# A transformer layer with eight experts on one core: the tile plan is cut by five ages of rows, and the last layernorm's pieces move among the tiles

## The chip, the core and the metric

The kernel runs on one core of a Trainium2 chip. The core has a matrix engine (TensorE, PE in the profile), a vector engine (VectorE, DVE), an activation engine (ScalarE, ACT), GpSimd (POOL), a queue engine that issues most transfers (SyncE, SP) and 16 DMA engines. The metric is the device time of one execution in microseconds. A shorter time is better.

## What is computed

Four batches of 1024 tokens with 256 features pass through one attention block and one mixture of experts, each followed by a residual sum and a layernorm.

```python
x = _layernorm(x + attention(x))          # 16 heads, causal, scores clipped to +-80
x = _layernorm(x + experts(x))
# experts: probs = softmax(x @ Wg); the two largest of 8 are kept per token
#   y = relu(xs @ W1[e] + b1[e]) @ W2[e] + b2[e], weighed by its probability,
#   and the two results of a token are added
```

## The kernel before

The attention is done batch by batch. A batch has 96 units (`u` from 0 to 95) of two heads and one tile of 128 keys; for each, PE makes the scores (`qk`), ACT takes the exponential, DVE clips it (`clip`, L1160), POOL masks the diagonal ones (`mask`, L1410) and PE multiplies by the values (`pv`), six units behind `qk`. The rest of the work of a batch, its output projection (`wo`), its first layernorm and its routing, is placed at fixed units of the next batch (`PLAN`, `NORM_AT`, `ROUTE_AT`, `POS_AT`). So in the last batch, b = 3, DVE handles the rows of batch 2: it takes the four `wo` results at units 5, 9, 15 and 17 (L1047 to L1055), normalizes from unit 20 on (L1152), and has the position of every row at unit 59. POOL then sends each row to its expert's region in memory (`scatter`, L1429).

The experts work on tiles of 128 rows. Every expert has a region in `expert_in_scratch`, rows arrive in it in the order of the batches, and each region is cut into tiles. Together there are never more than `MOE_TILES` = 71 tiles, and 71 are always run. A table (`table`) says for each tile which expert's weights and which rows to read. Its first `SECOND` = 41 entries are made by nine plan stages at units 60, 63, ... 84 of batch 3, from the counts of three batches; the other 30 by nine more stages behind tiles 13 to 21 (`plan_stage`, each of its steps followed by a wait for itself). The first tiles are run while the last batch's rows are still being finished (`TAIL`, an order written out by hand for all engines).

A tile n is one `turn(n)` on every engine. PE transposes the rows of tile n+1 (L806), does the up product of tile n (L819) and the down product of tile n-1 (L831). DVE makes destinations of tile n, weighs tile n-1 (`expert_out`, L1328 and L1332), and POOL stores it with an indirect DMA (`send_rows`, L1456). SP loads the rows of tile n (L500) once tile n-6 has been weighed, so SP's n is some six tiles ahead of PE's; expert weights (L508) are loaded eight tiles ahead of that.

The last layernorm works on 16 pieces of 256 tokens. SP loads a piece (`piece_in`, two DMAs, L536 and L537, 256 KB each), DVE adds the two halves and takes the statistics (`stats_of`, L1339 to L1347), POOL makes the reciprocal root (`rstds_of`, L1466 and L1469), DVE the shift (`shift_of`, L1353), ACT scales (`piece_done`, L976) and SP stores (`piece_out`, L543). A piece may be loaded only when all tiles with rows of its tokens have been stored (`all_stored`). Before the change the tiles come in three ages: 0 to 40 whole tiles of the first three batches, up to `THIRD` = 55 all that is left of these, and then the last batch's. So the twelve pieces of the first three batches are loaded at SP's n = 62 to 70, behind `all_stored(55)`; nine of them (`EARLY`) have their statistics taken in DVE's turns 60 to 69. The four pieces of batch 3 are loaded behind `all_stored(71)`. Each engine works in the order in which its instructions stand, so a step that is late holds all that follows on its engine.

Of the kernel before, what the change touches and what calls it, by code (L numbers as in the profile page):

```python
# [24 lines left out]
ALU = mybir.AluOpType  # L25
# [31 lines left out]
TAIL_TILES = 24  # L57
# [9 lines left out]
LAST_BEHIND = 7  # L67
# [41 lines left out]
PLAN_AT, PLAN_EVERY, PLAN_STAGES = 60, 3, 9  # L109
LAST_JOBS = {3 * PER_G + 16: ("at", 0), 3 * PER_G + 18: ("at", 1)}  # L110
# [70 lines left out]
TAIL += [step for k in range(PLAN_STAGES) for step in (("tile", 13 + k), ("plan", k))]  # L181
TAIL += [("tile", n) for n in range(13 + PLAN_STAGES, TAIL_TILES)]
# [52 lines left out]
def layer(nc, x, w_dq, w_uq, w_qr, w_dkv, w_uk, w_uv, w_kr, w_o, wg, w1, b1, w2, b2,  # L235
          c_ident, c_sel, c_rope, c_rope_q, c_tri, c_iota, out):
    ctx = ExitStack()
    with ctx:
# [36 lines left out]
        plan = sb("plan", [P, MOE_TILES * (E + 3) + (E + 1) * (TOKENS // P) + 11 * E + ROW])  # L275
# [116 lines left out]
        cmp = piece(0, NT, E)  # L392
# [3 lines left out]
        n_tiles, ends, starts, row_shift, done = (piece(NT * (E + 3) + (E + 1) * NTHR + i * 2 * E, 2 * E) for i in range(5))  # L396
        zero_rows = piece(NT * (E + 3) + (E + 1) * NTHR + 11 * E, ROW)
        ceils = piece(NT * (E + 3) + (E + 1) * NTHR + 10 * E, E)
# [50 lines left out]
        with nc.Block() as block:  # L449
            @block.sync  # L450
            def _(sp):
# [99 lines left out]
                for n in range(4, MOE_TILES):  # L551
# [6 lines left out]
                    ahead = min(W1_AHEAD, W1_AHEAD - 4 + max(0, (n - TAIL_TILES) // 4))  # L558
# [11 lines left out]
                    if n == LOADS_AT[0]:  # L570
                        all_stored(THIRD)
# [433 lines left out]
            def _(dve):  # L1005
# [156 lines left out]
                def body(b, late, nxt):  # L1162
                    for u in range(NU):
# [31 lines left out]
                        if b == B - 1 and PLAN_AT <= u < PLAN_AT + PLAN_STAGES * PLAN_EVERY and (u - PLAN_AT) % PLAN_EVERY == 0:  # L1195
                            plan_stage((u - PLAN_AT) // PLAN_EVERY, False)
# [9 lines left out]
                def plan_stage(stage, second):  # L1206

                    lo, hi = (SECOND, NT) if second else (0, SECOND)
                    n, counts = hi - lo, load[:, 0, :]
                    lists = 2 if second else 1  # L1210
                    kinds = lists * E
                    by_size, by_kind = [P, E, NTHR], [P, n, kinds]
                    te, ru, rr, r128 = tile_expert[:, lo:hi], tile_u[:, 0:n], tile_r[:, 0:n], t128[:, 0:n]
                    some = plan[:, 0:n * kinds].rearrange("p (a b) -> p a b", a=n)
                    size, end, start, shift_, base = (v[:, 0:kinds] for v in (n_tiles, ends, starts, row_shift, done))
                    end2 = end.rearrange("p (l e) -> p l e", l=lists)
                    if stage == 0:
                        for l in range(lists):
                            plan_step(nc.vector.tensor_scalar(row_shift[:, l * E:(l + 1) * E], iota[:, 0:E], float(REGION),
                                                              None, ALU.mult))  # L1220
                        if second:
                            nc.vector.tensor_tensor(tail_row[:], counts, row_shift[:, 0:E], ALU.add).then_inc(tails_ready, 1)
                        else:
                            nc.vector.memset(zero_rows, 0.0).then_inc(s_zero_rows, 1)
                            plan_step(nc.vector.tensor_scalar(thr, iota[:, 0:NTHR], float(P), None, ALU.mult))
                    elif stage == 1:
                        plan_step(nc.vector.tensor_tensor(over, counts.unsqueeze(2).to_broadcast(by_size),
                                                          thr.unsqueeze(1).to_broadcast(by_size), ALU.is_gt))
                        if second:
                            plan_step(nc.vector.tensor_reduce(size[:, E:2 * E], over, AX.X, ALU.add))  # L1230
                            plan_step(nc.vector.tensor_tensor(size[:, E:2 * E], size[:, E:2 * E], ceils, ALU.subtract))
                            plan_step(nc.vector.tensor_tensor(size[:, 0:E], ceils, base[:, 0:E], ALU.subtract))
                        else:
                            plan_step(nc.vector.tensor_reduce(ceils, over, AX.X, ALU.add))
                            plan_step(nc.vector.tensor_tensor(over, counts.unsqueeze(2).to_broadcast(by_size),
                                                              thr.unsqueeze(1).to_broadcast(by_size), ALU.is_ge))
                            plan_step(nc.vector.tensor_reduce(size, over, AX.X, ALU.add))
                            plan_step(nc.vector.tensor_scalar(size, size, -1.0, None, ALU.add))
# [133 lines left out]
                for kind, n in TAIL:  # L1372
# [14 lines left out]
                    elif kind == "plan":  # L1387
                        plan_stage(n, True)
                    elif kind == "tile":
                        turn(n)  # L1390
# [152 lines left out]
```

## Time and profile before

| | us |
|---|---|
| median of 3 runs | 808.22 (806.85 to 808.53) |
| the profiled execution | 809.46 |
| its span in the trace | 807.7 |
| PE busy | 750.1 (93%) |
| DVE busy | 503.8 (62%) |
| ACT busy | 465.9 (58%) |
| POOL busy | 278.9 (35%) |
| DMA queue of SP and ACT, share of 16 engines | 30.4% |

The span is the time from the first to the last recorded event; 1.76 us of the profiled execution lie outside it. An engine's busy time is an average over stages with different limits, so it says little of the end of the kernel, where PE has nothing left to do.

### The profile page before, as it was taken

The numbers are of one execution on the slowest core, as the hardware profiler recorded it, in microseconds if no ns is written. First come the engines' busy times: TensorE is split into PE (matmuls) and PEld (weight loads), VectorE is DVE, ScalarE is ACT, GpSimd is POOL, SyncE is SP. The second block draws the span as 40 slices with busy tenths as digits, with TensorE's granted clock in tenths as the row PEclk, the third lists the DMA queues.
The fourth block names the chain that finished last, engine by engine and source line by source line (L and its number), as shares of the span: only waits on it lengthen the run. The fifth ranks groups of instructions, "written<-read, shape, count | busy, mean of one in ns | idle before, by whom it ended". The sixth has DMA issues, their size and how long they took to land.

```text
span 807.7 us, 18837 instructions
## 1 busy us (share of the span) xinstructions
PE 750.1 (93%) x5787; PEld 432.6 (54%) x5787; DVE 503.8 (62%) x1502; ACT 465.9 (58%) x881; POOL 278.9 (35%) x444
## 2 busy tenths in 40 slices
PE   6898999999999999999999888999999999999970
PEld 3322333433333433333433223889999999999970
DVE  1575665687776677866777897547663333333675
ACT  2668658657767667677567577343344343433544
POOL 2132131131266131256231267123554222222454
PEclk9999999999999999999999999999999999999995
DMA  6001900000013000011100012866889877778846
GB/s 167 1 2 30 336 2 2 1 1 15 17 44 115 25 2 2 27 40 68 53 1 2 2 47 75 295 209 193 249 281 288 273 234 221 211 211 270 262 148 228
DMA packets 61761, 93.89 MB, mean 116 GB/s; under 512 B 10272, under 2 KB 32640, under 8 KB 61536
## 3 DMA queue, kind: packets, MB, share of 16 engines
q1 hardware_dynamic: 53792, 73.74, 30.4%
q0 software_dynamic: 6480, 17.83, 5.8%
q10 hardware_dynamic: 1392, 1.12, 0.5%
q8 instruction: 49, 0.80, 0.4%
q14 instruction: 48, 0.39, 0.1%
HBM read 69.45 MB, written 23.22 MB: 115 GB/s over the span
## 4 chain that ended last, share of the span: by engine, by line
PE 76%; DVE 8%; ACT 5%; issue 5%; POOL 2%; DMA 2%; SPq 1%; DVEq 0%; ACTq 0%; POOLq 0%
PE scores L733 16%; PE scores L819 14%; PE scores L831 14%; PE acc L753 12%; ACT p_sb L867 4%; PE scores L665 4%; PE misc L682 3%; DVE p_sb L1160 2%; PE misc L659 2%; PE scores L806 2%; PE misc L670 2%; PE misc L639 1%; POOL expert_in_scratch L1429 1%; PE misc L634 1%; DVE fst L1343 1%
## 5 line engine op out<-in xcount | busy, mean ns | idle before, releaser
L867 ACT ACTIVATE p_sb<-scores 128x1024 f32<-128x1024 f32 (+3 forms) x384 | 295.2, 816 | 139.8 <-PE scores L733 139.7
L1160 DVE TENSOR_SCALAR p_sb<-p_sb 128x1024 f32<-128x1024 f32 (+3 forms) x384 | 228.6, 609 | 99.3 <-ACT p_sb L867 95.9
L1410 POOL TENSOR_SCALAR_AFFINE_SELECT p_sb<-p_sb 128x256 f32<-128x256 f32 x256 | 111.4, 449 | 295.6 <-DVE p_sb L1160 295.4
L733 PE MATMUL scores<-heads 32*128 32x512 f32 (+3 forms) x1536 | 178.1, 532 | 22.2 <-ACT p_sb L867 19.1
L753 PE MATMUL acc<-p_sb,v_aug 128*17 128x512 f32 (+3 forms) x1536 | 161.0, 491 | 0.2 <-POOL p_sb L1410 0.2
L968 ACT ACTIVATE x_t<-scores,b_t 128x128 f32<-128x128 f32 x284 | 81.3, 368 | 103.3 <-PE scores L819 102.7
L831 PE MATMUL scores<-w_sb,x_t 128*128 x568 | 134.2, 379 | 0.0
L1456 POOL DMA_INDIRECT expert_out_scratch<-x_in,dest x71 | 70.1, 987 | 175.4 <-DVE dest L1321 107.5
L733 PEld LDWEIGHTS scores<-heads 32*128 32x128 f32 x1536 | 62.0, 183 | 102.1 <-ACT p_sb L867 66.6
L831 PEld LDWEIGHTS scores<-w_sb,x_t 128*128 128x128 f32 x568 | 102.5, 190 | 11.1
L1328 DVE TENSOR_TENSOR x_t<-scores,b_sb 128x256 f32<-128x256 f32 x71 | 30.2, 425 | 122.7 <-PE scores L831 115.6
L753 PEld LDWEIGHTS acc<-p_sb,v_aug 128*17 128x17 f32 x1536 | 25.6, 95 | 104.6 <-issue 66.4
L1429 POOL DMA_INDIRECT expert_in_scratch<-z,pos x64 | 68.0, 1063 | 37.0 <-DVE pos L1145 20.0
L959 ACT COPY x_t<-scores 128x256 f32<-128x256 f32 x71 | 26.5, 373 | 46.1 <-PE scores L806 46.1
L819 PE MATMUL scores<-x_t,w_sb 128*128 128x128 f32 x384 | 47.0, 275 | 0.2 <-DMA w_sb<-in_L_ffn_W_dram 0.2
L819 PEld LDWEIGHTS scores<-x_t,w_sb 128*128 128x128 f32 x384 | 44.8, 192 | 0.6 <-issue 0.4
L819 PE MATMUL scores<-x_t,heads 128*128 128x128 f32 x368 | 44.8, 275 | 0.0
L819 PEld LDWEIGHTS scores<-x_t,heads 128*128 128x128 f32 x368 | 43.0, 192 | 0.1
L665 PE MATMUL scores<-latent,wup 64*128 64x512 f32 x128 | 36.1, 641 | 0.0
L682 PE MATMUL misc<-wo,attn_t 128*128 128x256 f32 x120 | 29.8, 391 | 0.3 <-DVE z L1047 0.3
L1025 DVE TENSOR_TENSOR heads<-scores,rope 128x512 f32<-128x512 f32 x32 | 22.1, 689 | 12.2 <-PE scores L665 11.0
L682 PEld LDWEIGHTS misc<-wo,attn_t 128*128 128x128 f32 x120 | 21.6, 189 | 13.1 <-issue 5.5
(178 smaller groups left out, 709.0 us busy)
## 6 DMA issues: line engine op xcount, KB each, us to landing
w_sb<-in_L_ffn_W_dram SPq DMA_DIRECT2D x32, 512.0 KB, 4.9
heads<-in_L_ffn_W_dram SPq DMA_DIRECT2D x23, 512.0 KB, 4.9
v_aug<-in_L_ffn_W_dram SPq DMA_DIRECT2D x12, 512.0 KB, 4.1
z<-in_L_ffn_W_dram SPq DMA_DIRECT2D x12, 512.0 KB, 4.3
kr<-expert_in_scratch SPq DMA_DIRECT2D x36, 130.0 KB, 2.9
latent<-expert_in_scratch SPq DMA_DIRECT2D x35, 130.0 KB, 3.5
p_sb<-expert_out_scratch SPq DMA_DIRECT2D x16, 256.0 KB, 3.8
out_dram<-p_sb SPq DMA_DIRECT2D x16, 256.0 KB
```

The costliest lines, as they stand in the source:

```text
L665: mm = nc.tensor.matmul(bank, wup[rows, g].rearrange("p j d -> p (j d)"), latent[rows, c * CHUNK:(c + 1) * CHUNK], start=True, stop=True)
L682: mm = nc.tensor.matmul(misc[:, t * D:(t + 1) * D], attn_t[:, n % 2, dt, t * P:(t + 1) * P], wo[:, dt, :], start=dt == 0, stop=dt == DT - 1)
L733: mm = nc.tensor.matmul(scores[:, SCORES_AT[b, u + j // 2] % S_SLOTS, j % 2, o:CHUNK], heads[rows, g % 2, 1, kt * P:(kt + 1) * P], heads[r ...
L753: mm = nc.tensor.matmul(acc[QUAD * j:QUAD * j + DH + 1, o:CHUNK], v_aug[:, b % 2, kt, 4 * g + j, :], p_sb[:, (u + j // 2) % P_SLOTS, j % 2 ...
L819: mm = nc.tensor.matmul(ps_h[slot][:, f * P:(f + 1) * P], w1_t[held][:, dt, f * P:(f + 1) * P], xs_t[:, slot, dt, :], start=dt == 0, stop= ...
L831: mm = nc.tensor.matmul(ps_y[slot][:, 0:D], h_t[:, slot, f, :], w2_sb[:, e, f, :], start=f == 0, stop=f == FT - 1)
L867: nc.scalar.activation(p_sb[:, u % P_SLOTS, :, o:CHUNK], scores[:, SCORES_AT[b, u] % S_SLOTS, :, o:CHUNK], ACT.Exp, scale=SCALE).then_inc( ...
L968: out = nc.scalar.activation(h_t[:, slot, f, :], ps_h[slot][:, f * P:(f + 1) * P], ACT.Relu, scale=2.0, bias=b1_t[:, bass.ds(e * FT + f, 1)])
L1160: nc.vector.tensor_scalar(pp, pp, EXP_LO, EXP_HI, ALU.max, ALU.min).then_inc(s_clip, 1)
L1410: nc.gpsimd.affine_select(out=pp, in_=pp, compare_op=ALU.is_ge, fill=0.0, base=0, pattern=[[0, 2], [1, P]], channel_multiplier=-1).then_in ...
L1429: nc.gpsimd.indirect_dma_start(out=xs_d, out_offset=bass.IndirectOffsetOnAxis(ap=pos[:, k, t:t + 1], axis=0), in_=z[:, b % 2, t, :], in_of ...
L1456: nc.gpsimd.indirect_dma_start(out=y_d, out_offset=bass.IndirectOffsetOnAxis(ap=dest[:, slot], axis=0), in_=y[:, slot, :], in_offset=None) ...
```

## The change

The tiles are planned in more ages. `plan_two` runs six stages at units 2, 5, 8, 11, 14 and 17 of batch 3 and plans the whole tiles of the first two batches; `plan_three` runs nine stages at units 60 to 84 and completes the first 41 entries; `plan_rest` runs thirteen stages behind tiles 13 to 25 and orders the other 30 tiles by four ages: what is left of two batches (complete at tile `FIRST_TWO` = 49), what is left of three (tile 55), the rows of the last batch without its last 256 tokens (tile `LAST_PIECE` = 67), and the rest.

All twelve old pieces have their statistics taken in DVE's turns 54 to 57, 59 to 62 and 64 to 67. They are loaded at SP's n = 56 to 59, 61 to 64 and 66 to 69, the first eight behind `all_stored(49)`, the other four behind `all_stored(55)`. After the loop SP stores pieces 0 to 7, waits for tile 67's predecessors, loads pieces 12 to 14, stores 8 to 10, waits for all tiles, loads piece 15, and stores 11 to 15.

```diff
-TAIL_TILES = 24
+TAIL_TILES = 28
-EARLY = 9
-LOADS_AT = [THIRD + 7 + 3 * i // 4 for i in range(OLD_PIECES)]
-STATS_AT = {THIRD + 5 + i + (i > 3): i for i in range(EARLY)}
+FIRST_TWO = SECOND + E
+LAST_PIECE = ((TOKENS - 2 * P) * TOPK + E * (P - 1)) // P
+EARLY = OLD_PIECES
+STATS_AT = {FIRST_TWO + 5 + i + i // 4: i for i in range(EARLY)}
+LOADS_AT = [at + 2 for at in STATS_AT]
-LAST_BEHIND = 7
+OUT_FIRST = 8
+FIRST_PLAN_AT, FIRST_STAGES, LAST_STAGES = 2, 6, 13
...
                     if n == LOADS_AT[0]:
+                        all_stored(FIRST_TWO)
+                    if n == LOADS_AT[OLD_PIECES * 2 // 3]:
                         all_stored(THIRD)
...
-                for i in range(LAST_BEHIND):
+                for i in range(OUT_FIRST):
+                    piece_out(i)
+                all_stored(LAST_PIECE)
+                for i in range(OLD_PIECES, PIECES - 1):
+                    piece_in(i)
+                for i in range(OUT_FIRST, OLD_PIECES - 1):
                     piece_out(i)
                 all_stored(MOE_TILES)
-                for i in range(OLD_PIECES, PIECES):
-                    piece_in(i)
-                for i in range(LAST_BEHIND, PIECES):
+                piece_in(PIECES - 1)
+                for i in range(OLD_PIECES - 1, PIECES):
                     piece_out(i)
...
+                            plan_three((u - PLAN_AT) // PLAN_EVERY)
+                        if (b == B - 1 and FIRST_PLAN_AT <= u < FIRST_PLAN_AT + FIRST_STAGES * PLAN_EVERY
+                                and (u - FIRST_PLAN_AT) % PLAN_EVERY == 0):
+                            plan_two((u - FIRST_PLAN_AT) // PLAN_EVERY)
...
+                def plan_two(stage):
+                    if stage == 0:
+                        plan_step(nc.vector.tensor_scalar(thr, iota[:, 0:NTHR], float(P), None, ALU.mult))
+                        regions(range(2))
+                        compare(counts, ALU.is_gt)
+                        plan_step(nc.vector.tensor_reduce(ceil2, over, AX.X, ALU.add))
+                    elif stage == 1:
+                        compare(counts, ALU.is_ge)
+                        plan_step(nc.vector.tensor_reduce(full2, over, AX.X, ALU.add))
+                        plan_step(nc.vector.tensor_scalar(full2, full2, -1.0, None, ALU.add))
+                        plan_step(nc.vector.tensor_copy(ends[:, a_], full2))
+                    elif stage == 2:
+                        summed(ends[:, a_], 1, range(1, 5))
+                    elif stage == 3:
+                        summed(ends[:, a_], 1, range(5, E))
+                        plan_step(nc.vector.tensor_tensor(starts[:, a_], ends[:, a_], full2, ALU.subtract))
+                        shifts(row_shift[:, a_], starts[:, a_])
+                    elif stage == 4:
+                        reached(n, ends[:, a_], te)
+                        picked(n, 0, row_shift[:, a_], te)
+                    elif stage == 5:
+                        gathered(n, E, rr)
...
-                for i in range(EARLY, PIECES):
+                for i in range(EARLY, PIECES - 1):
                     stats_of(i)
-                    shift_of(i - EARLY + len(SHIFTS_AT))
-                for i in range(PIECES - EARLY + len(SHIFTS_AT), PIECES):
-                    shift_of(i)
+                    if i > EARLY:
+                        shift_of(i - 1)
+                shift_of(PIECES - 2)
+                stats_of(PIECES - 1)
+                shift_of(PIECES - 1)
```

`compare` is one comparison of 128x256 elements; `reached` a comparison and a sum over 41x8 elements in the first two plans and over 30x16 in the last; `picked` a comparison and a product of that size; `gathered` a sum of that size; `summed` one addition of one element for each expert; `regions` and `shifts` are one small step for each list. Stage 5 of `plan_two` has four more steps of 41 elements.

## Rows read from the trace of the kernel before

**Rows 1.** The page: busy us (share of the span) and instructions by engine.
```profile
PE 750.1 (93%) x5787; PEld 432.6 (54%) x5787; DVE 503.8 (62%) x1502; ACT 465.9 (58%) x881; POOL 278.9 (35%) x444
```
**Rows 2.** Chain of waits, one tile's turn: start us, us, what.
```profile
755.75 0.22 PE scores L806 x2
...
757.75 1.73 PE scores L831 x8
```
**Rows 3.** Timeline behind the last tiles: start us, us, engine, line, operation, names.
```profile
779.77 3.62 PE L831 MATMUL scores<-w_sb,x_t 128*128 x16
784.88 0.53 DVE L1332 SCALAR_TENSOR_TENSOR x_in<-x_t,row_gate,latent 128x256 f32<-128x256 f32 x1
786.45 0.72 POOL L1469 TENSOR_TENSOR frs<-frs,fexpo 128x2 f32<-128x2 f32 x1
787.36 1.52 POOL L1456 DMA_INDIRECT expert_out_scratch<-x_in,dest  x1 [0.20 <-DVE fmv L1347]
793.94 0.69 DVE L1339 TENSOR_TENSOR p_sb<-p_sb,attn 128x512 f32<-128x512 f32 x1 [2.85 <-DMA attn<-expert_out_scratch]
803.43 0.16 DVE L1353 SCALAR_TENSOR_TENSOR shift<-fmv,frs 128x2 f32<-128x2 f32 x1 [1.19 <-POOL frs L1469]
```
**Rows 4.** Chain of waits in the last 25 us.
```profile
787.36 2.96 DMA expert_out_scratch<-x_in,dest
...
790.87 0.42 SPq L537
...
791.82 4.51 DMA attn<-expert_out_scratch
...
800.19 0.70 DVE p_sb L1339
...
801.94 0.15 DVE fmv L1347
...
804.25 0.98 ACT p_sb L976 x2
```
**Rows 5.** Timeline: DVE weighs in two turns with statistics, one without; POOL sends.
```profile
775.36 0.42 DVE L1328 TENSOR_TENSOR x_t<-scores,b_sb 128x256 f32<-128x256 f32 x1 [0.65 <-issue]
779.31 0.42 DVE L1328 TENSOR_TENSOR x_t<-scores,b_sb 128x256 f32<-128x256 f32 x1 [0.69 <-issue]
718.55 0.42 DVE L1328 TENSOR_TENSOR x_t<-scores,b_sb 128x256 f32<-128x256 f32 x1 [2.33 <-PE scores L831]
720.28 0.96 POOL L1456 DMA_INDIRECT expert_out_scratch<-x_in,dest  x1 [2.77 <-DVE dest L1321]
```
**Rows 6.** Stretches: PE, PEld, DVE, ACT, POOL busy, granted clock, DMA share, GB/s.
```profile
739.70:743.40 3.70, 3.70 (x28) 3.44 (x27) 1.34 (x6) 1.48 (x6) 0.93 (x2) 1.00 1.01 358
783.40:787.00 3.60, 0.00 (x0) 0.00 (x0) 3.06 (x7) 0.30 (x1) 1.86 (x3) 1.00 0.41 152
787.00:790.00 3.00, 0.00 (x0) 0.00 (x0) 2.69 (x11) 1.86 (x4) 2.62 (x4) 0.56 0.14 46
```
**Rows 7.** Timeline of DVE: steps of the first plan, one form each.
```profile
470.71 0.43 DVE L1235 TENSOR_TENSOR plan<-load,plan 128x256 f32<-128x256 f32 x1
474.02 1.11 DVE L1242 TENSOR_TENSOR plan<-plan 128x1 f32<-128x1 f32 x4
478.55 0.70 DVE L1250 TENSOR_TENSOR plan<-iota,plan 128x328 f32<-128x328 f32 x1
```
**Rows 8.** Timeline of DVE in batch 3: first and last wait in units 2 to 17.
```profile
389.10 1.26 DVE L1160 TENSOR_SCALAR p_sb<-p_sb 128x768 f32<-128x768 f32 x2 [0.33 <-ACT p_sb L867]
412.82 0.69 DVE L1047 TENSOR_TENSOR z<-misc,z 128x512 f32<-128x512 f32 x1 [0.97 <-PE misc L682]
```
**Rows 9.** Chain of waits in batch 3, from the clip to PE.
```profile
417.80 1.68 POOL rstd L1420
420.88 0.63 PE misc L689 x4
```
**Rows 10.** Timeline of DVE in the second plan: widest step, and its wait.
```profile
592.45 0.65 DVE L1263 TENSOR_TENSOR plan<-iota,tile_expert 128x480 f32<-128x480 f32 x1
```

More of the change, by code:

```diff
@@ L180 @@
         ("tile", 12), ("send", 1)]
-TAIL += [step for k in range(PLAN_STAGES) for step in (("tile", 13 + k), ("plan", k))]
-TAIL += [("tile", n) for n in range(13 + PLAN_STAGES, TAIL_TILES)]
+TAIL += [step for k in range(LAST_STAGES) for step in (("tile", 13 + k), ("plan", k))]
+TAIL += [("tile", n) for n in range(13 + LAST_STAGES, TAIL_TILES)]
 TAIL_ACC = (("at", 2), ("wo", 2), ("x1t", 0), ("lg", 0), ("x1t", 2), ("lg", 2), ("lg", 3))
@@ L395, in layer @@
         thr = piece(NT * (E + 3) + E * NTHR, NTHR)
-        n_tiles, ends, starts, row_shift, done = (piece(NT * (E + 3) + (E + 1) * NTHR + i * 2 * E, 2 * E) for i in range(5))
-        zero_rows = piece(NT * (E + 3) + (E + 1) * NTHR + 11 * E, ROW)
-        ceils = piece(NT * (E + 3) + (E + 1) * NTHR + 10 * E, E)
+        vectors = NT * (E + 3) + (E + 1) * NTHR
+        n_tiles, ends, starts, row_shift = (piece(vectors + i * 4 * E, 4 * E) for i in range(4))
+        bounds = piece(vectors + 16 * E, 5 * E)
+        full2 = piece(vectors + 21 * E, E)
+        zero_rows = piece(vectors + 22 * E, ROW)
         stats = sb("stats", [P, TILES, 6], where=A)
@@ new lines, in picked @@
+                def picked(n, first, values, which):
+                    kinds = values.shape[-1]
+                    some = plan[:, 0:n * kinds].rearrange("p (a b) -> p a b", a=n)
+                    plan_step(nc.vector.tensor_tensor(some, iota[:, first:first + kinds].unsqueeze(1).to_broadcast([P, n, kinds]),
+                                                      which.unsqueeze(2).to_broadcast([P, n, kinds]), ALU.is_equal))
+                    plan_step(nc.vector.tensor_tensor(some, some, values.unsqueeze(1).to_broadcast([P, n, kinds]),
+                                                      ALU.mult))
@@ new lines, in gathered, with summed @@
+                def gathered(n, kinds, to):
+                    some = plan[:, 0:n * kinds].rearrange("p (a b) -> p a b", a=n)
+                    plan_step(nc.vector.tensor_reduce(to, some, AX.X, ALU.add))
+                def summed(end, lists, experts):
+                    v = end.rearrange("p (l e) -> p l e", l=lists)
+                    for e in experts:
+                        plan_step(nc.vector.tensor_tensor(v[:, :, e:e + 1], v[:, :, e:e + 1], v[:, :, e - 1:e], ALU.add))
+                a_, b_ = slice(0, E), slice(E, 2 * E)
@@ new lines, in plan_three @@
+                def plan_three(stage):
+                    n, counts = SECOND, load[:, 0, :]
+                    te, rr, tb, rb = tile_expert[:, 0:n], tile_u[:, 0:n], tile_r[:, 0:n], t128[:, 0:n]
+                    size, end, start, shift_, base = n_tiles[:, b_], ends[:, b_], starts[:, b_], row_shift[:, b_], bounds[:, a_]
+                    if stage == 0:
+                        nc.vector.memset(zero_rows, 0.0).then_inc(s_zero_rows, 1)
+                        compare(counts, ALU.is_gt)
+                        plan_step(nc.vector.tensor_reduce(ceil3, over, AX.X, ALU.add))
+                    elif stage == 1:
+                        compare(counts, ALU.is_ge)
+                        plan_step(nc.vector.tensor_reduce(size, over, AX.X, ALU.add))
+                        plan_step(nc.vector.scalar_tensor_tensor(size, size, -1.0, full2, ALU.add, ALU.subtract))
+                        plan_step(nc.vector.tensor_copy(end, size))
+                        plan_step(nc.vector.tensor_tensor(end[:, 0:1], end[:, 0:1], ends[:, E - 1:E], ALU.add))
+                    elif stage == 2:
+                        summed(end, 1, range(1, 5))
+                    elif stage == 3:
+                        summed(end, 1, range(5, E))
+                        plan_step(nc.vector.tensor_tensor(start, end, size, ALU.subtract))
```

142 lines of the change are left out of this document (79 added, 63 removed).

## The prediction

> **What bounds the kernel now.** I read the page first: PE is busy for 93% of the span [rows 1], so most of the kernel is PE's. The chain of waits through the tiles shows nothing but PE, turn after turn, with no gap: from 755.75 to 757.75 + 1.73 = 759.48, 3.73 us, of which the transposes and the up product are the first 2.00 [rows 2]. PE works 3.74 us a turn over many turns. That holds until PE's last product ends at 779.77 + 3.62 = 783.39 [rows 3]. The span ends at 807.72, so the last 24.3 us have no PE work. Their chain, from the chain of waits and the timeline, is: DVE weighs the last tile until 785.41, POOL sends it at 787.36 [rows 3], it lands at 790.32, SP issues the loads of four pieces, DVE sums the first of them at 793.94 and the last at 800.19, and POOL, DVE, ACT and the last store follow [rows 3, 4]. The other place that I read is batch 3 of the attention, units 2 to 17, where new plan steps go: there PE waits 0.4 us in 26, while DVE has waits between its clips [rows 8].
>
> **The tail.** All times are those of the old trace, as if nothing moved before.
> 1. DVE is late at the end. A turn with statistics takes it 779.31 - 775.36 = 3.95 us [rows 5], more than PE's 3.74, so after five in a row it still weighs tile 69 when PE is done. In the new order turns 68 to 70 carry no statistics. The last weighing then starts as in the plain turn, just behind PE's end, at 783.45, and the send follows its start by 720.28 - 718.55 = 1.73 us [rows 5]: at 785.2 instead of 787.36. POOL, which held the send until its root ended at 787.17 [rows 3], has no root there any more.
> 2. The send takes 2.96 us to land in the old trace [rows 4], where the instruction itself took 1.52 us [rows 3]; a plain one takes 0.96 [rows 5]. I take 2.6 and land at 787.8 (2.4 to 3.0).
> 3. SP: wait and two issues, 790.32 to 791.29 in the old chain [rows 4], 0.97 us: 788.8.
> 4. The data of one piece. The first of the four old ones came 793.94 - 791.29 = 2.65 us behind its issue [rows 3, 4]: 791.45. The next one took 4.51 [rows 4] with four pieces in flight; now one is.
> 5. Pieces 12 to 14 must be summed by then. They are loaded behind tile 66, which is weighed near 771.8; send and landing bring 776 or 777, six issues of about 0.45 us 780, the data 783 to 784.5. DVE is free at 784.4 and needs 801.94 + 0.15 - 800.19 = 1.9 us for each [rows 4], until 790.1. The wait for piece 14's root and the shift add 803.43 + 0.16 - 802.09 = 1.5 us [rows 3, 4]: 791.6. So DVE and the data meet, and the piece starts at 791.6.
> 6. From there the old way: 1.9 us of sum and statistics, 1.3 us until the shift starts (803.43 - 802.09), 0.16 to ACT, and 1.09 of ACT. In the old run ACT was 0.5 us late by the piece before, and ended at 805.23 [rows 4]; the store took the last 2.49 us. 791.6 + 1.9 + 1.3 + 0.2 + 1.1 + 2.5 = 798.6.
>
> The tail gains 807.7 - 798.6 = 9.1 us; I take 8.9, with 7 and 10 as ends (5 if the early pieces are late).
>
> At step 2 a rule bears on the size. The row shows POOL's send at 1.52 us, started 0.12 us after DVE had begun a sum of two halves. The Trainium skill, SBUF — State Buffer, section Who interferes with whom, says that a DVE instruction with two SBUF inputs contends with a GpSimd instruction that reads SBUF. By it the new send, which starts when DVE's sum of piece 12 is over, would go back to about 1 us; without it the tail would end 0.4 us later. The trace agrees as far as one row can.
>
> **Tiles 54 to 67.** Per five turns DVE now does four with statistics. It falls 4 x 0.21 = 0.84 us behind and catches up in the fifth. PE needs a result two tiles later: its next product in the same buffer starts 3.74 + 2.00 = 5.7 us after the last one ended [rows 2], and the old trace had DVE up to 1.5 us late without one wait of PE. So this costs nothing; the cover is PE's double buffer, and without it the cost would be about 0.2 us a turn, 2.5 us. On SP, each of twelve turns gets two loads of 256 KB behind its row load and, up to n = 62, its weight load. The old trace moves 358 GB/s in one turn, at a DMA share of 1.01 [rows 6]. Now some six turns ask for about this much. Weights are some eight tiles ahead and rows five, so a lag of a few us reaches nobody. `all_stored(49)` stands at n = 56, when tile 50 is weighed, 7.5 us after tile 48; a send lands in about 5. Behind this wait stand the pieces and later row loads; a store late by 2 us would still cost nothing. I take 0 (0 to 2).
>
> **The last plan**, thirteen stages behind tiles 13 to 25. The dearest stage has four steps of 128x480, at 0.65 us [rows 10] and 0.03 between them, and one small one: 2.9 us at most, beside about 2 us of a plain turn. That is over 3.74 by 1.2 at worst, in two turns, against PE's 5.7. The table is wanted at SP's n = 35, four tiles later. Cost 0.
>
> **The first plan**, six stages on DVE in units 2 to 17 of batch 3. Steps at their spacing in the old plan, that is duration and 0.03 us [rows 7]: stage 0 has a 256-wide comparison and a sum of the same, 0.46 each, and three small ones, 0.6: 1.5. Stage 1 the same pair and two small ones: 1.5. Stage 2 four single additions, 1.15 as a block. Stage 3 three of these and two small ones: 1.3. Stage 4 four 328-wide ones, 0.73 for the first and 0.5 to 0.6 for the others: 2.4. Stage 5 one of 0.5 and four of 0.23: 1.5. Sum 9.35 us.
> DVE's waits in that stretch are ten, from 0.33 at 389.10 to 0.97 at 412.82 [rows 8], with a sum of 6.7. They can take steps in, since clips are wanted only six units later. 9.35 - 6.7 = 2.6 us are left over. Who is late next: DVE's clips of units 17 to 19, POOL's masks of them, behind these on POOL the root of the first layernorm (1.68 us), then DVE's first normalized rows, then PE's transposes of them at 420.88 [rows 9]. This chain is tight in the old trace, with PE waiting 0.8 us at its end, so the 2.6 us arrive at PE. Nothing later gives them back: ACT has no backlog there, and POOL's last scatters, SP's first loads and PE's first tile all hang on the same row of events. Bounds: below 0 there is nothing, as DVE gets no less work here; 9.35 above.
> **`plan_three`** keeps nine stages and drops some steps. Stage 0 grows by about 0.6 us, stage 1 falls by 0.8, stage 7 by 1.0. Before the last masks the balance is near zero, and what goes after them is not on POOL's way. I take -0.2 (0 to -1).
>
> **Sum.** -8.9 + 2.6 - 0.2 = -6.5 us. The profiled execution took 809.46, with 1.76 outside its span, and would become 803.0; the median of the runs is 1.24 below it, so 808.22 - 6.5 = 801.7.
>
> **Rivals.**
> - A, the forecast: 801.7, between 800 and 804. Chance 0.66.
> - B, the first plan is hidden: clips and stages slip into waits, and the root's inputs are ready in time. For it: PE hardly waits in the stretch, and the clip has a lead of six units. Against it: the tight chain [rows 9]. 808.2 - 8.9 = 799.3. Chance 0.18.
> - C, the pieces come late: DMA engines are full, the first eight stores of pieces go out at once before tile 66's rows, and pieces 12 to 14 land 3 us late. For it: 4.51 us for a loaded piece [rows 4]. Against it: 1.5 us of slack and a queue that is drained by then. 804.7. Chance 0.09.
> - D, slower or no change: the first plan reaches PE whole. A `wo` result that DVE takes late holds PE's next product, PE holds ACT's exponential, and the wait of DVE that should take a stage in moves along with it. For it: three of the ten waits are for PE's `wo`. Against it: the other seven are for ACT. Then +9.35 - 8.9 gives 808.7; it decides if more than 8.9 of the 9.35 us pass, and at 7 the sum is still 806. Chance 0.05.
> - E, the clock. PE would wait some 2.6 us in two parts around unit 22. In the old trace PE's granted clock is 1.00 for 3.6 us after its last product and falls to the lower level, 1.2 GHz, in the next 3 [rows 6]. Should it fall at unit 22, PE's work there takes double; ten us of it cost 5: 806.7. Against it: products stand between the two parts. Chance 0.02. The Trainium skill, TensorE: Matmul & The Clock Gate, section on HAM oscillation, warns that idle gaps put the clock back to its lower level; the trace agrees for the end of the kernel only.
>
> **Range and chances.** 798.8 to 805.8: it takes in A, B and C, and leaves out the upper part of D and E and the far ends. A measurement of this kernel can tell about 0.2%, 1.6 us. Faster than 806.6: A, B, C and half of E, 0.93. Within 0.2%: 0.03. Slower, above 809.8: 0.04.
>
> **What would show it.** POOL's last send about 1.8 us behind PE's last product (4.0 before); four DVE sums behind it, three at once and one alone; 15.5 us from PE's end to the span's end (24.3 before). In batch 3 a longer wait of PE before its first transposes of normalized rows, by 2 to 3 us, and the first tile as much later. PE without waits in tiles 13 to 67. I am wrong if PE waits for `expert_out`, for rows or for weights there, if pieces 12 to 14 hold DVE, or if the first tile is later by more than 5 us.

## The result and the profile after

The changed kernel took 803.51 us (median of 5 runs, 802.77 to 804.63); the kernel before took 808.53 beside it (5 runs, 806.85 to 810.03). The ratio is 0.9935, with an interval of 0.9915 to 0.9954: about 5 us faster. The forecast was 801.7, with a range of 798.8 to 805.8. Its profiled execution took 803.58, of which 801.6 are span. Line numbers are ten higher on PE and ACT, and on DVE and POOL about a hundred higher from the plan on.

The page of the changed kernel, busy time by engine and the clock by slice (PE 2.2 us and DVE 12.2 us above [rows 1]):
```profile
PE 752.3 (94%) x5787; PEld 432.8 (54%) x5787; DVE 516.0 (64%) x1541; ACT 465.1 (58%) x881; POOL 280.0 (35%) x444
```
PE has the same 5787 products and yet is busy longer. That is the first sign that some of them ran slower.

I cut both traces at four landmarks: PE's first `qk` product (21.71 before, 20.25 after), the first `wo` of batch 3 (391.26 and 389.81), PE's first transpose of the first tile (507.72 and 510.42), and PE's end (783.39 and 786.15). With the ends of the spans (807.7 and 801.6), the differences are:

| stretch | before | after | difference |
|---|---|---|---|
| start to first `qk` | 21.71 | 20.25 | -1.46 |
| first `qk` to first `wo` of batch 3 | 369.55 | 369.56 | 0.0 |
| first `wo` of batch 3 to first tile | 116.46 | 120.61 | +4.15 |
| first tile to PE's end | 275.67 | 275.73 | +0.06 |
| PE's end to the span's end | 24.31 | 15.45 | -8.86 |

The first row is no part of the change (both kernels do the same there, and in the thirteen traces of this case that stretch takes from 19.45 to 22.60 us; it is the spread of one execution). Without it this pair shows -4.65.

**The tail.** Timeline of the changed kernel behind the last tiles: start us, us, engine, line, operation, names, and in brackets the idle time before with its releaser. They answer to [rows 3]:
```profile
784.69 1.46 PE L841 MATMUL scores<-w_sb,x_t 128*128 x6
...
787.16 0.68 DVE L1443 TENSOR_TENSOR p_sb<-p_sb,attn 128x512 f32<-128x512 f32 x1
...
788.02 0.96 POOL L1562 DMA_INDIRECT expert_out_scratch<-x_in,dest  x1 [0.76 <-DVE x_in L1436]
788.96 0.66 DVE L1443 TENSOR_TENSOR p_sb<-p_sb,attn 128x512 f32<-128x512 f32 x1
...
790.83 0.69 DVE L1443 TENSOR_TENSOR p_sb<-p_sb,attn 128x512 f32<-128x512 f32 x1
...
794.07 0.16 DVE L1457 SCALAR_TENSOR_TENSOR shift<-fmv,frs 128x2 f32<-128x2 f32 x1 [1.29 <-POOL frs L1575]
...
794.37 0.69 DVE L1443 TENSOR_TENSOR p_sb<-p_sb,attn 128x512 f32<-128x512 f32 x1
```
PE ends at 784.69 + 1.46 = 786.15. The send starts 1.87 us later. Its instruction takes 0.96 us, where the old one took 1.52 [rows 3]; DVE's sum of piece 12 is over by then, at 787.16 + 0.68 = 787.84. Three sums (pieces 12 to 14) follow each other with their data at hand, and the last one stands alone at 794.37, 8.22 us behind PE's end.

The chain of waits of the same kernel, which answers to [rows 4]:
```profile
788.02 2.40 DMA expert_out_scratch<-x_in,dest
...
790.59 0.33 SPq L540
...
790.96 3.31 DMA attn<-expert_out_scratch
...
797.61 0.17 DVE shift L1457
```
One send lands in 2.40 us, and one piece comes in 3.31, where the old chain had 2.96 and, for the second of four pieces, 4.51 [rows 4].

**Batch 3.** PE's groups from 389 to the first tile, with busy us, mean ns, and idle us with its releasers. First the kernel before, then the changed one:
```profile
L682 PE MATMUL misc<-wo,attn_t 128*128 128x256 f32 x48 | 12.0, 392 | 0.3 <-DVE z L1047 0.3
L670 PE MATMUL misc<-ident,o_t 128*128 128x128 f32 x32 | 5.2, 286 | 0.9 <-DVE b_t L1194 0.9
L689 PE MATMUL misc<-ident,z 128*128 128x128 f32 x16 | 2.6, 285 | 0.8 <-DVE z L1152 0.8
```
```profile
L763 PE MATMUL acc<-p_sb,v_aug 128*17 128x512 f32 (+3 forms) x376 | 41.1, 512 | 0.3 <-POOL p_sb L1516 0.3
L692 PE MATMUL misc<-wo,attn_t 128*128 128x256 f32 x48 | 12.0, 392 | 1.0 <-DVE attn L1047 0.7 <-DVE z L1057 0.3
L699 PE MATMUL misc<-ident,z 128*128 128x128 f32 x16 | 3.1, 322 | 1.9 <-DVE z L1162 1.9
```
Three waits are new or longer: 0.68 us for `attn` ahead of the second `wo`, 1.88 instead of 0.78 for the normalized rows, and 0.28 for a mask, together 2.06 of the +2.20 up to these transposes. The stretches of the changed kernel behind them, where the seven numbers after the length are PE, PEld, DVE, ACT, POOL, the granted clock and the DMA share, and the last GB/s:
```profile
420.00:422.00 2.00, 0.37 (x4) 0.40 (x4) 1.74 (x5) 0.98 (x2) 1.47 (x4) 1.00 0.00 0
422.00:424.00 2.00, 2.00 (x20) 0.49 (x18) 2.00 (x4) 1.41 (x3) 0.92 (x2) 0.79 0.00 0
424.00:426.00 2.00, 2.00 (x15) 1.20 (x12) 2.00 (x5) 1.28 (x2) 0.92 (x2) 0.50 0.00 0
426.00:428.00 2.00, 2.00 (x22) 0.61 (x20) 1.05 (x4) 1.61 (x3) 0.86 (x2) 0.86 0.00 0
```
PE works 0.37 us of the first stretch, and then its granted clock is 0.50, the lower level of 1.2 GHz, and back at 1.00 some 4 us later. The kernel before has 1.00 in all four. So three questions go to the chip: is the tail's gain what the forecast says it is, what makes up the +4.15, and does the clock fall because PE idles?

### The profile page after: what moved, and what is told of

Same layout as the page of the kernel before. It is cut to its first block, busy times and chain, and to the rows that moved or that the text cites. A ratio compares the mean times of both kernels' runs of the same rounds, so it can differ in the third digit from the quotient of the medians.

```text
span 801.6 us, 18891 instructions
## 1 busy us (share of the span) xinstructions
PE 752.3 (94%) x5787; PEld 432.8 (54%) x5787; DVE 516.0 (64%) x1541; ACT 465.1 (58%) x881; POOL 280.0 (35%) x444
## 3 DMA queue, kind: packets, MB, share of 16 engines
q10 hardware_dynamic: 1392, 1.12, 0.5%
## 4 chain that ended last, share of the span: by engine, by line
PE 79%; DVE 6%; ACT 5%; issue 4%; POOL 3%; DMA 2%; SPq 1%; ACTq 0%; POOLq 0%; DVEq 0%
PE scores L743 17%; PE scores L829 16%; PE scores L841 15%; PE acc L763 12%; ACT p_sb L877 4%; PE scores L675 3%; PE misc L692 3%; DVE p_sb L1170 2%; PE misc L669 2%; PE scores L816 2%; PE misc L680 2%; PE misc L649 1%; POOL expert_in_scratch L1535 1%; PE misc L644 1%; PE misc L663 1%
```

## The experiments

Each ran beside the kernel before, on the same chip. "To the first transposes" is the time from the first `wo` of batch 3 to PE's first transposes of normalized rows (29.62 before, 31.82 after: +2.20), "to the first tile" the 116.46 of the table.

**1. The first plan's steps alone.** The kernel before, with 27 DVE steps of the widths of `plan_two` on a buffer of their own, results unused, at the same six units.
```
+    if b == B - 1 and u in (2, 5, 8, 11, 14, 17):
+        extra_plan((u - 2) // 3)
```


> The kernel before with one addition: the 27 DVE steps of the first plan, of the same kinds and widths, at the same units 2, 5, 8, 11, 14 and 17 of batch 3, writing to a scratch tile of their own. Its result is not used. Theory 1 (DVE's waits take in what they can, the rest reaches PE through the mask, the root and the first normalized rows): PE's transposes of these rows come 2.2 to 2.6 us later against the units before them, as in the changed kernel, and the time rises by that, plus 1.5 to 2.2 us if PE's clock then falls for some us as it did in the changed kernel: +2.2 to +4.8 us. Rival D (the whole plan passes): +9. Rival B (hidden): 0.

It took 812.41 us (10 runs, 811.62 to 814.93); ratio 1.0044 (1.0014 to 1.0074), so the steps cost between 1.1 and 6.0 us; the trace is sharper. To the first transposes +2.19, to the first tile +3.68, the tail as before (24.7). Its stretches:
```profile
422.00:424.00 2.00, 0.72 (x4) 0.63 (x4) 2.00 (x6) 0.64 (x1) 1.45 (x4) 0.85 0.00 0
424.00:426.00 2.00, 2.00 (x14) 0.67 (x16) 2.00 (x4) 0.65 (x2) 0.65 (x3) 0.50 0.00 0
```
The loss in batch 3 is the DVE steps' own, the fall of the clock with it; neither needs the new tail or the new tile plan. The 0.47 us to the changed kernel's +4.15 belong to `plan_three`, which isn't in this kernel (experiment 4).

**2. A few steps at one unit.** The kernel before, with 3 or 7 small DVE steps at unit 17 only, where stage 5 stands.
```
+    if b == B - 1 and u == 17:
+        for _ in range(3):          # 7 in the second kernel
+            xstep(nc.vector.tensor_scalar(scratch2[:, 0:E], iota[:, 0:E], ...))
```


> The kernel before with three small DVE steps (about 0.6 us together, result not used) at unit 17 of batch 3, ahead of the clip. Theory 1: no wait of DVE is left between them and the root, so PE waits 0.6 us more before its transposes (1.4 instead of 0.8). Clock theory (PE's clock falls behind a wait of about 2 us at this place, not behind one of 0.8): it shows whether 1.4 us is enough; I expect not, granted clock 1.00 in the ten us after, time +0.6.

> As the last one, with seven small steps (about 1.4 us). Theory 1: PE waits 2.2 us before the transposes. Clock theory: this is as long as in the changed kernel (1.9), so the granted clock falls to its lower level for about 3 us and costs another 1.5: time +2.9. Without a fall: +1.4.

One run each. Three steps delay the first transposes by 0.61 us, seven by 1.44: a step costs 0.2 us and all of it arrives at PE. So at unit 17 nothing is hidden, and stage 5 (413.87 to 415.24, 1.37 us) passes whole. I had expected the clock to fall with seven steps. It didn't, though PE waited the same 1.88 us:
```profile
420.72 0.63 PE L691 MATMUL misc<-ident,z 128*128 128x128 f32 x4 [1.88 <-DVE z L1154]
422.69 0.66 PE L691 MATMUL misc<-ident,z 128*128 128x128 f32 x4
```
0.66 us for the second four transposes is the full clock (1.12 in the changed kernel at 423.97). The length of that one wait doesn't decide it.

**3. Stages 4 and 5 behind unit 22.** The changed kernel, with its last two stages at units 34 and 37.
```
-    plan_two((u - FIRST_PLAN_AT) // PLAN_EVERY)         # units 2, 5, ... 17
+    if b == B - 1 and u in (2, 5, 8, 11, 34, 37):
+        plan_two((2, 5, 8, 11, 34, 37).index(u))
```


> The changed kernel with stages 4 and 5 of the first plan moved from units 14 and 17 to units 34 and 37 of batch 3. Theory 1: the first four stages are 5.4 us, less than DVE's waits before unit 22, so the transposes of the normalized rows are not late, PE's wait before them is about 0.8 us as in the kernel before, and the clock stays at its upper level there; the kernel gains 2 to 4 us on the changed one, to about 800. If what counts is DVE's total work in batch 3, nothing changes: 803.5.

It took 801.55 us (4 runs, 798.55 to 805.59); ratio 0.9893 (0.983 to 0.9957), too wide to order it against the changed kernel. Its trace is sharp:
```profile
402.30 1.99 PE L692 MATMUL misc<-wo,attn_t 128*128 128x256 f32 x8 [0.69 <-DVE attn L1047]
...
425.08 0.63 PE L699 MATMUL misc<-ident,z 128*128 128x128 f32 x4 [0.78 <-DVE z L1162]
```
To the first transposes +0.74, to the first tile +1.21, and the clock stays at 1.00. Stages 4 and 5 (3.5 us of DVE) cost 1.46 up to there where they stood, which is what experiment 2 gives for stage 5 alone; that stage 4 costs nothing follows from this difference, it wasn't run by itself. What is left, 0.7 us, is one wait: stages 0 and 1 make DVE late with `attn` of unit 8, and PE's `wo` waits for it.

**4. The first plan in batch 2.** The changed kernel, with the six stages in the last third of batch 2, when their inputs are there.
```
-    if (b == B - 1 and FIRST_PLAN_AT <= u < ... )
-        plan_two((u - FIRST_PLAN_AT) // PLAN_EVERY)
+    if b == B - 2 and u in (66, 71, 76, 81, 86, 91):
+        plan_two((66, 71, 76, 81, 86, 91).index(u))
```


> The changed kernel with the whole first plan moved one batch ahead: its six stages stand at units 66, 71, 76, 81, 86 and 91 of batch 2, where its counts are already complete and DVE waits between clips; nothing of it is left in batch 3 before unit 60. Theory 1: those steps meet DVE's waits and no tight chain, so PE is not late in either batch, and the tail's gain of 8.9 us stands alone: 799.5. If DVE's work reaches PE wherever it stands: 803 as the changed kernel.

It took 801.4 us (6 runs, 800.02 to 802.75); ratio 0.9918 (0.9899 to 0.9936). No run of it is above the fastest of the changed kernel (802.77). To the first transposes 0.00, to the first tile +0.46; its steps cost some 0.9 us in batch 2. PE's groups in batch 3:
```profile
L692 PE MATMUL misc<-wo,attn_t 128*128 128x256 f32 x48 | 12.0, 392 | 0.3 <-DVE z L1057 0.3
...
L680 PE MATMUL misc<-ident,o_t 128*128 128x128 f32 x32 | 5.3, 287 | 1.6 <-DVE b_t L1204 1.6
L699 PE MATMUL misc<-ident,z 128*128 128x128 f32 x16 | 2.6, 285 | 0.8 <-DVE z L1162 0.8
```
The waits for `attn` and for the rows are as before the change. One has grown, from 0.9 to 1.6: DVE's copy of the bias, `b_t`, at unit 61. That is where the +0.46 begins, and it belongs to `plan_three`: its stage 0 stands at unit 60, right ahead of that copy, and PE's misc bank is held until the copy is made.

**5. The stages of `plan_three` two units later.** Experiment 4 with one number changed.
```
-PLAN_AT, PLAN_EVERY, PLAN_STAGES = 60, 3, 9
+PLAN_AT, PLAN_EVERY, PLAN_STAGES = 62, 3, 9
```


> The kernel with the first plan in batch 2 and, besides, the nine stages of plan_three two units later (units 62 to 86 instead of 60 to 84), so that its longer stage 0 no longer stands ahead of the bias evacuation of unit 61, for which PE's misc bank is held. Theory (the +0.5 us between unit 60 and the first tile is that held bank): PE has no added wait before ot at unit 61, the first tile 0.5 to 0.7 us earlier against the first wo of batch 3 than with stages at 60 (+0.46 over before), so -0.2 to 0.0, and a time of 800.8. Rival (DVE's added work costs wherever it stands, or the next job takes the wait): +0.3 to +0.5 stays, 801.4. A loss above that would mean the later stages reach the masks or scatters of the tail.

It took 801.27 us (6 runs, 799.3 to 801.79); ratio 0.9913 (0.9895 to 0.993), the same as experiment 4. In its trace PE no longer waits for `b_t`, as the theory says, but the first tile is still +0.39: the clock fell there, at 464 to 470, and PE's 512-wide scores took 1.84 us instead of 1.14, the products behind them 1.91 instead of 1.05.
```profile
465.60 1.84 PE L743 MATMUL scores<-heads 32*128 32x512 f32 x8 [0.88 <-ACT p_sb L877]
469.22 0.69 PE L680 MATMUL misc<-ident,o_t 128*128 128x128 f32 x4
```
So the held bank is shown as the cause of that wait; that its removal brings time isn't.

**6. PE kept busy at unit 22.** The changed kernel, with ten transposes of a constant into the misc bank, results unused, ahead of PE's wait for the normalized rows.
```
     elif kind == "x1t":
+        if b == B - 2 and n == 0:       # B - 1 in the first try
+            for i in range(10):
+                nc.tensor.transpose(misc[:, i % 4 * P:(i % 4 + 1) * P], ident[:], ident[:])
         pe.wait_ge(s_x1, b * 8 + 2 * n + 2)
```


> The changed kernel, with ten transposes of a constant put ahead of PE's wait for the first normalized rows of batch 3 (results unused). Four transposes there take 0.63 us, so the ten take about 1.6 us of the 1.88 us that PE waits, and delay nothing. Theory (PE's own idling at unit 22 lets the clock fall): granted clock 1.00 from 420 to 430, the stretch from the first wo of batch 3 to the first tile 1.5 us shorter than in the changed kernel (2.7 us above the kernel before instead of 4.15), 802.0. Rival (the added DVE steps or chance lower it, not PE's idling): the low clock between 422 and 427 stays, 4.15 stays, 803.5. The waits themselves (+2.2 us up to the transposes) stay in both.

The first try missed its place: that job is counted to the batch whose rows it takes, so with B - 1 the transposes stood among the tiles, at 529.99, where nothing waits. From the first tile to PE's end it took 276.85 us instead of 275.73, so they put 1.12 us on the path. It took 805.13 us (12 runs, 802.87 to 807.86); ratio 0.9969 (0.9955 to 0.9983). Up to there it is the changed kernel once more, and its trace repeats both falls of the clock, at 422 to 427 and at 466 to 471. With B - 2:

> The edit before this one put its ten transposes elsewhere: the transposes of normalized rows that PE does at unit 22 of batch 3 are counted to batch 2. Here they stand at unit 22, behind the 128x384 product that ends near 419.8, ahead of the wait of 1.88 us; results unused. Ten take about 1.6 us at full clock and delay nothing. Theory (PE's own idling at unit 22 lets the clock fall): granted clock 1.00 from 420 to 430, first wo of batch 3 to first tile 1.5 us shorter than in the changed kernel (+2.7 instead of +4.15 over before), 802.0. Rival (the added DVE steps, or something outside PE, lower the clock): the low clock between 422 and 427 stays and +4.15 stays, 803.5.

It took 802.16 us (5 runs, 801.39 to 802.94); ratio 0.9924 (0.9908 to 0.9941). Timeline of PE, and two stretches:
```profile
419.43 1.31 PE L698 MATMUL misc<-ident 128*128 128x128 f32 x10
421.28 0.66 PE L702 MATMUL misc<-ident,z 128*128 128x128 f32 x4 [0.54 <-DVE z L1165]
```
```profile
422.00:424.00 2.00, 2.00 (x24) 0.86 (x28) 2.00 (x4) 1.70 (x3) 0.68 (x2) 1.00 0.00 0
424.00:426.00 2.00, 2.00 (x24) 0.70 (x28) 2.00 (x5) 2.00 (x5) 0.91 (x2) 1.00 0.00 0
```
The clock is at 1.00 throughout. To the first transposes +2.11, to the first tile +2.67 where the forecast of the experiment was +2.7 and the changed kernel has +4.15. DVE's and POOL's work is the same as there. So it was PE's own idling that let the clock fall at unit 22, and the fall cost 1.5 us: from the first `wo` to the next transposes behind the low stretch (`ot`, 430.80 in the changed kernel) it is 40.99 us there and 39.53 here, where the transposes before it differ by 0.09. The filled wait has one trace. The other four runs agree with it: the mean granted clock over the span is 0.992 or 0.993 in all five, and 0.988 to 0.993 in those of the changed kernel. The Trainium skill, TensorE: Matmul & The Clock Gate, section HAM oscillation, names idle PE between bursts of matmuls as what makes the clock fall back, and its next section, A second HAM failure mode: psum-queue depth-cycling, small idle times between groups of matmuls too. This pair agrees with the second, with 0.50 behind 1.88 us of waiting and 1.00 behind 0.54; experiment 2 shows that one wait of the same length need not do it.

**7. All four last pieces behind the last store.** The changed kernel, with the early loads of pieces 12 to 14 undone.
```
-    all_stored(LAST_PIECE)
-    for i in range(OLD_PIECES, PIECES - 1):
-        piece_in(i)
     ...
     all_stored(MOE_TILES)
-    piece_in(PIECES - 1)
+    for i in range(OLD_PIECES, PIECES):
+        piece_in(i)
```


> The changed kernel, but all four pieces of the last batch are loaded behind the last tile's store, as before; plan and statistics beside tiles 54 to 67 stay. By the terms of the forecast the send still comes 2.1 us earlier and lands 2.5 us earlier, and the last sum is then again the fourth behind its load: the end is 6.4 us later than in the changed kernel, 2.5 us of the tail's 8.9 us are left: about 810. Rival: if the early pieces only moved queueing from one place to another, the loss is less than 3 us.

It took 810.96 us (10 runs, 809.05 to 812.47); ratio 1.0033 (1.002 to 1.0047): the whole gain is gone. Its tail is 23.5 us (PE ends at 787.20), 8.05 us longer than in the changed kernel, more than the 6.4 I had expected. (That it came out above the kernel before is not the tail's doing: its trace has the first tile at +5.76 instead of +4.15, with another fall of the clock at 494 to 498.)
```profile
795.30 0.69 DVE L1441 TENSOR_TENSOR p_sb<-p_sb,attn 128x512 f32<-128x512 f32 x1 [7.01 <-DMA attn<-expert_out_scratch]
...
797.24 0.69 DVE L1441 TENSOR_TENSOR p_sb<-p_sb,attn 128x512 f32<-128x512 f32 x1
800.17 0.69 DVE L1441 TENSOR_TENSOR p_sb<-p_sb,attn 128x512 f32<-128x512 f32 x1 [0.98 <-DMA attn<-expert_out_scratch]
803.52 0.69 DVE L1441 TENSOR_TENSOR p_sb<-p_sb,attn 128x512 f32<-128x512 f32 x1
```
Two things add to what I had counted: the third piece's data still holds DVE (0.98 us), and before the last sum DVE waits for POOL's root of piece 14, since the new order puts that shift ahead (3.35 us from sum to sum instead of 1.9). The earlier send (1.87 us behind PE's end here, 3.97 before) alone thus brings only 0.8 of the 8.9 us in this kernel. But 1.45 of the 8.05 us belong to DVE's order, which was made for the early pieces and isn't undone here. By an estimate from these rows the loads are worth 8.05 - 1.45 = 6.6 us, near the 6.4 expected, and the send alone would bring 2.3 with the old order; that kernel wasn't run.

**8. Statistics three turns later.** The changed kernel, with DVE's statistics in the last turns too, as before the change.
```
+STATS_AT = {at + 3: i for at, i in STATS_AT.items()}
-OUT_FIRST = 8
+OUT_FIRST = 5
```
(the stores of pieces 5 to 11 then come after the last piece's loads, and the late shifts ahead of piece 12)

> The changed kernel, but the statistics of the twelve old pieces stand three turns later, at 57 to 60, 62 to 65 and 67 to 70; their loads stay where they are, and SP stores five pieces instead of eight before it loads pieces 12 to 14. This brings back the late DVE and the POOL root in the last turns. By the forecast (step 1 of the tail) the last weighing is about 1 us later and the send is held by the root: the last send comes 1.5 to 2.2 us later against PE's end, and the end of the kernel as much: 805.5. If the send's place does not matter because pieces 12 to 14 are the bound, the time is 803.5.

It took 809.56 us (10 runs, 807.52 to 812.59); ratio 1.0017 (1.0001 to 1.0033), where I had expected 805.5. PE's end is at 789.09 and the tail 21.0. The send is at 793.47, 4.4 us behind PE's end (3.97 in the kernel before, 1.87 in the changed one):
```profile
793.47 1.07 POOL L1563 DMA_INDIRECT expert_out_scratch<-x_in,dest  x1 [1.08 <-DVE x_in L1435]
794.57 0.24 POOL L1573 TENSOR_SCALAR frs<-fmv 128x2 f32<-128x2 f32 x1
...
795.88 0.69 DVE L1442 TENSOR_TENSOR p_sb<-p_sb,attn 128x512 f32<-128x512 f32 x1
```
The miss is that I counted the send only. DVE's shift of piece 11 also waits for the root that POOL makes behind the send, and pieces 12 to 14 follow it, so the last piece's sum is held by DVE (802.90) and no longer by its data. The three turns without statistics and the early loads need each other.

**9. Half of the last piece scaled by DVE.** Experiment 4, with the second half of piece 15 scaled and shifted on DVE beside ACT's first half.
```
-    for t in range(PIECE):
+    for t in range(PIECE - (i == PIECES - 1)):          # ACT
+    nc.vector.tensor_scalar(last_row, last_row, frs[...], shift[...], ALU.mult, ALU.add)   # DVE
```


> The kernel with the first plan in batch 2, and DVE instead of ACT scales the second half of the last piece (0.4 us beside ACT's 0.6 us for the first half; ACT took 1.09 us for both). The chain behind the last root is shorter by about 0.5 us: 799.0, if the last store's landing does not depend on it.

It took 801.11 us (5 runs, 800.62 to 802.18); ratio 0.991 (0.9892 to 0.9928). The tail is 15.29 us, and 15.35 in experiment 4.
```profile
796.66 0.60 ACT L989 ACTIVATE p_sb<-p_sb,shift,frs 128x256 f32<-128x256 f32 x1 [2.35 <-DVE shift L1459]
796.73 0.41 DVE L1509 TENSOR_SCALAR p_sb<-p_sb,frs,shift 128x256 f32<-128x256 f32 x1
```
The two halves run side by side. DVE's ends at 797.14 and ACT's at 797.26, 0.49 us earlier against the shift than the 1.09 us of ACT alone. But from there to the span's end it is 3.1 us, and 2.7 in experiment 4: the last store took about as much longer. Why isn't shown, with one trace of each; no difference to experiment 4 can be measured.

Experiments 4, 5 and 9 are faster than the kernel before by about 7 us. None of their 17 runs is above 802.75, and none of the changed kernel's five is below 802.77; but they did not all run beside one another, and the intervals of the ratios overlap. They can't be told apart.

## Why the prediction was right, and where it was off

**The tail: right in size and in its steps.** Forecast -8.9, measured -8.86. The send 1.87 us behind PE's end (forecast 1.8); landing 2.40 (2.6); SP's loads issued by 791.39 (forecast PE's end + 5.4, measured + 5.2); piece 15's sum at PE's end + 8.22 (8.2). One step is off: counted as in the forecast, from SP's last issue to the sum, the lone piece took 794.37 - 791.39 = 2.98 us, not 2.65. (The 3.31 of the chain runs from the start of that issue to the landing; the first of the four old pieces has 3.0 by that count, so being alone didn't make it faster.) The earlier landing made up for part of it. As forecast, DVE and the data meet: the shift of piece 14 ends at 794.23 and the sum starts at 794.37. Experiment 7 shows that without the early pieces 8 of the 8.9 us are lost, about 6.6 of them by the loads and 1.45 by DVE's order; experiment 8 that the early pieces carry this only if DVE has no statistics in the last turns.

**Tiles 54 to 67 and the last plan: nothing, as forecast.** First tile to PE's end is 0.06 us longer. PE's products in the tiles of the changed kernel:
```profile
L841 PE MATMUL scores<-w_sb,x_t 128*128 x560 | 132.3, 379 | 0.0
L829 PE MATMUL scores<-x_t,heads 128*128 128x128 f32 x368 | 44.8, 275 | 0.0
...
720.00:740.00 20.00, 20.00 (x139) 18.54 (x138) 13.04 (x52) 8.91 (x30) 7.46 (x11) 1.00 0.95 318
```
They have no idle time, even where the DMA share is 0.95 over 20 us. That the double buffer and the tiles loaded ahead cover it is argued; no run takes either away.

**The first plan: +2.2 against +2.6, by another way.** The steps measured 8.1 us and not 9.35 (1.6, 1.3, 0.8, 1.0, 2.1 and 1.4 for stages 0 to 5): the single additions took 0.82 for four where I took 1.15 from [rows 7]. The timeline of DVE in the changed kernel, stage 2 and the first and last step of stage 5:
```profile
397.45 0.82 DVE L1263 TENSOR_TENSOR plan<-plan 128x1 f32<-128x1 f32 x4
...
413.87 0.46 DVE L1257 TENSOR_REDUCE plan<-plan 128x41 f32<-128x328 f32 x1
...
415.04 0.20 DVE L1295 TENSOR_TENSOR tile_expert<-tile_expert,plan 128x41 f32<-128x41 f32 x1
```
The idea of one pool of waits that fills up, with the rest arriving, was wrong in kind, and that its 2.6 came near the 2.2 is luck. By experiments 2 and 3 the place decides: stage 5 passes whole (1.37 us of steps; the seven small ones there passed with 1.44), stage 4 is hidden whole by the difference, and of stages 0 to 3 only some 0.75 passes, through PE's `wo`, which waits for DVE's `attn`. That last one is near to the mechanism of rival D, in which PE's `wo` is held by a late DVE; it is real, and small. There I had misread the waits, too: by the timeline, four of DVE's ten are for PE's `wo` and six for ACT, not three and seven.

**`plan_three`: +0.5 against -0.2.** I counted its steps and not what stands behind them. Stage 0 grew, and right behind it on DVE is the copy for which PE's bank is held: 0.9 us of waiting became 1.6 in the trace of experiment 4.

**The clock: +1.5, in no term of the sum.** Rival E had the place and the mechanism, and I gave it 0.02 with "products stand between the two parts" against it. All five profiles that have the whole first plan in batch 3 and PE idle at unit 22 (the changed kernel, experiments 1, 7 and 8, and the first try of 6) show the fall, and the one with PE kept busy doesn't. It need not come in every execution: one of the changed kernel's five runs has a mean clock of 0.993, the value of the traces without any fall before the tail (experiments 4 and 6), and took 802.77. Rival E's price, 5 us, was too high: it took ten us of work at the lower level, and the stretches above show the clock back at 1.00 after about four.

**The sum.** -8.9 + 2.2 + 1.5 + 0.5 = -4.7, and the pair shows -4.65. By the medians it is -5.0. The forecast of -6.5 was 1.5 to 1.9 us too good: 1.5 for the clock and 0.7 for `plan_three`, less 0.4 for the first plan. 

**What stays open.** Why do seven small steps at unit 17 leave the clock alone (experiment 2, one trace), and the whole plan doesn't? The two differ in the 0.68 us of waiting some 24 us earlier, in DVE's work in between, and in when the stretch comes in the run; none of these was tried by itself. The second low stretch of the changed kernel, at 466 to 471, has no longer waits of PE ahead of it than the kernel before has, 0.49 and 0.88 us, and the same two waits stand in the second kernel of experiment 6, where the clock stays at 1.00; its cause wasn't tested. The clock also fell in some traces at places that the edit doesn't touch: at 24 to 32 in experiment 3, at 38 to 42 in 8 and 9, at 64 to 70 in 1, at 494 to 500 in 7 and 8. The first of these comes with 2.6 us between the first `qk` and the first `wo` of batch 3 (372.12 instead of 369.56), in the slowest of that kernel's four executions.

## What to carry to other kernels

Extra work on a helper engine isn't priced by its sum against that engine's idle time, but by what is queued right behind each piece: here a piece at the end of a tight chain arrived in full, one ahead of the copy that frees the matmul engine's bank made the matmul engine wait, and the one three units before the tight chain cost nothing. Price a wait of TensorE with its follow-up, too: here a wait of 1.88 us was followed by three to four us at half the clock in five of the six traces that had it, and filling the wait with products that nobody uses gave 1.5 us back. At a kernel's end, load all that is ready before the last store, and keep the engine that sums free of other work for the last turns; here the second without the first brought 0.8 us (2.3 by an estimate, had DVE's order been put back too), the first without the second 3.3, and both together 8.9.

## What the runs showed of the hardware

- The granted clock falls to 0.50 inside a kernel whose PE is busy 94% of the span. Four kernels are alike up to the tiles (the changed one, those of experiments 7 and 8, and the first of 6): all four fall at unit 22, only two of them again at 466 to 471, and the other two at 494 to 500 instead. The fall at unit 22 costs 1.5 us, the one at 494 to 500 costs 1.6 (first `wo` to an `ot` behind it 107.8 us instead of 106.2). The one at 466 to 471 costs nothing: the slower scores use up the wait for `b_t`, which is gone there (no idle time before `ot` at 471.03), and from the `ot` before it to this one it is 11.43 us in the changed kernel and 11.42 in the second kernel of experiment 6, which has no fall.
- Of four pieces of 512 KB asked for one behind the other (experiment 7), the second halves landed 3.2 to 6.5 us after their issue, the third's after 6.16, with a DMA share of 1.00 and 292 GB/s in the stretch 794 to 796. The lone one's landed after 3.31.
- The tail's send landed in 2.40 us in the changed kernel and in 2.41 in experiment 7, against 2.96 in the kernel before, where the instruction took 1.52 us instead of 0.96.
